# Output scales multiplied into the second weights by GpSimd, and attention's last stores awaited in the last stage

## The edit

The output scales are no longer applied to `y`. GpSimd multiplies each of the 16 chunks of the second weights by them in place, once, in the first group of tiles, and ScalarE's split of a chunk waits for that in the first group. In the attention stage SyncE no longer waits for the last stores before the stage ends; the last stage waits for them before it reads on or frees their buffers.

```diff
@@ phase_b, gpsimd
+            def scale_down(c):
+                if c >= LEAD:
+                    pool.wait_ge(w_loaded[c], 32)
+                pool.tensor_tensor(down_chunk(c), down_chunk(c), down_scale[:, :], ALU.mult).then_inc(down_scaled, 1)
+
+            pool.wait_ge(scale_done, 1)
+            for c in range(LEAD):
+                scale_down(c)
             pool.wait_ge(ab["xres_loaded"], 16 * B)
             pool.tensor_tensor(xres[:, :], tmp[:, :], xres[:, :], ALU.add).then_inc(x1_done, 1)
...
+            scale_down(2)
             pool.wait_ge(z_done, 1)
...
+            for c in range(3, 10):
+                scale_down(c)
             pool.wait_ge(head_loaded, 32)
...
             pool.tensor_tensor(head_scale, head_clip, half, ALU.pow).then_inc(head_scaled, 1)
+            for c in range(10, IC):
+                scale_down(c)
@@ phase_b, scalar
+                if g == 0:
+                    act.wait_ge(down_scaled, c + 1)
                 act.activation(wd[0][:, p, :], down_chunk(c), ACT.Copy).then_inc(wd_hi, 1)
@@ phase_b, vector
                 if c == IC - 1:
                     dve.wait_ge(x_loaded, 16 * g + 16)
-                    dve.wait_ge(scale_done, 1)
                     for k in range(TILES[g]):
                         dve.wait_ge(y_ready, first_tile[g] + k + 1)
-                        dve.tensor_tensor(y[k][:, :], y[k][:, :], down_scale[:, :], ALU.mult).then_inc(y_scaled, 1)
-                    for k in range(TILES[g]):
-                        dve.wait_ge(y_scaled, first_tile[g] + k + 1)
                         dve.tensor_tensor(xio[:, k, :], y[k][:, :], xio[:, k, :], ALU.add).then_inc(x_done, 1)
@@ phase_c_attention, sync
-            for i in range(2):
-                sp.wait_ge(x_stored[i], 16 * (TILES // 2))
-                sp.wait_ge(n_stored[i], 16 * (TILES // 2))
@@ phase_d, sync
                 if b % BPG == BPG - 1 and b // BPG + 3 < NG:
+                    for i in range(2):
+                        sp.wait_ge(qd["x3_stored"][i], 16 * (B * S // P // 2))
+                        sp.wait_ge(qd["n3_stored"][i], 16 * (B * S // P // 2))
@@ phase_d, scalar
             def output_weights_hi(n):
                 act.wait_ge(w_loaded["p"], 16)
+                for i in range(2):
+                    act.wait_ge(qd["x3_stored"][i], 16 * (B * S // P // 2))
+                    act.wait_ge(qd["n3_stored"][i], 16 * (B * S // P // 2))
```

More of the change, by code:

```diff
@@ L1110, in phase_b @@
         xt_loaded = [m.sem(f"xt_loaded{g}") for g in range(GROUPS)]
-        x_loaded, x_done, y_ready, y_scaled = (m.sem(n) for n in ("x_loaded", "x_done", "y_ready", "y_scaled"))
+        x_loaded, x_done, y_ready, down_scaled = (m.sem(n) for n in ("x_loaded", "x_done", "y_ready", "down_scaled"))
         x_stored = bq["x2_stored"]
@@ L1744, in phase_c_attention @@
         q_loaded, k_loaded, v_loaded = qd["q_loaded"], qd["k_loaded"], qd["v_loaded"]
-        x_loaded, x_stored, n_stored = ([m.sem(f"{n}{i}") for i in range(2)] for n in ("x_loaded", "x_stored", "n_stored"))
+        x_loaded = [m.sem(f"x_loaded{i}") for i in range(2)]
+        x_stored, n_stored = qd["x3_stored"], qd["n3_stored"]
         q_hi, q_split, k_hi, k_split, v_hi, v_split = (m.sem(n) for n in ("q_hi", "q_split", "k_hi", "k_split", "v_hi", "v_split"))
@@ L2595, in flamingo_layers @@
             }
-            for name in ("q_loaded", "k_loaded", "v_loaded"):
+            for name in ("q_loaded", "k_loaded", "v_loaded", "x3_stored", "n3_stored"):
                 qd[name] = [m.sem(f"{name}{i}") for i in range(RAW)]
```

## The computation

```python
x = x + jnp.tanh(g_ffn[0]) * _L0_ffn_ref(_layernorm(x, axis=-1), ...)

def _L0_ffn_ref(input, SU_ug, SU_dp, Wscale_ug, Wscale_dp, W_up, W_gate, W_down):
    x = fwht(x * SU_ug) / SCALE
    x_up = x @ W_up.T * (Wscale_ug[:INTER] * SCALE)
    x_gate = x @ W_gate.T * (Wscale_ug[INTER:] * SCALE)
    x = jax.nn.silu(x_gate) * x_up
    x = fwht(x * SU_dp) / SCALE
    x = x @ W_down.T * (Wscale_dp * SCALE)      # 2048 -> 512, then one scale for each output column
```

## Where the time went without the edit

| | |
|---|---|
| time, median of 3 runs | 2073.02 us (2071.93 to 2073.62) |
| profiled execution, its own time | 2075.35 us |
| span of the profile | 2073.6 us |
| TensorE (PE) busy | 2003.5 us, 97% |
| VectorE (DVE), ScalarE (ACT), GpSimd (POOL) busy | 60%, 56%, 40% |
| TensorE busy in 630 to 660, 660 to 700, 735 to 760 us | 30.00 of 30, 40.00 of 40, 25.00 of 25 us |
| granted clock of TensorE, 1070 to 1076, 1076 to 1082, 1082 to 1090 us | 0.69, 0.50, 0.93 |
| granted clock, 1780 to 1788, 1788 to 1794, 1794 to 1800 us | 0.85, 0.50, 0.84 |
| GpSimd's add of 112x512 float32 (L1223), starting at 601.63 us | 1.27 us |
| L1365 VectorE `y` times scales, 128x512, x14 | median 700 ns |

### Profiler output for the unedited kernel

The page is one execution under the profiler, slowest core; times in us unless marked ns, Lnnn a source line. Parts: engine busy times, 40 slices in busy tenths (PEclk is TensorE's granted clock), DMA queues, the critical chain, the costliest instruction groups (busy, mean ns, idle before and its releaser), DMA issues. The chain is left out here.

```text
span 2073.6 us, 37475 instructions
## 1 busy us (share of the span) xinstructions
PE 2003.5 (97%) x13368; PEld 1681.3 (81%) x13368; DVE 1239.8 (60%) x2346; ACT 1159.2 (56%) x3063; POOL 826.3 (40%) x997
## 2 busy tenths in 40 slices
PE   8999999999989999999989997899999999899998
PEld 6877777777768888898868886799999999778886
DVE  6766666666644553565445555666666666466665
ACT  5666666666643333353333445877777777355544
POOL 3525536445311000000004445888888878022222
PEclk9999999999999999999999998999999999999999
DMA  6436446454265210203003344333333332311001
GB/s 179 146 101 184 126 126 212 118 153 141 88 206 201 86 61 1 71 1 117 1 26 105 118 121 147 85 98 99 114 100 109 93 113 89 112 61 51 28 28 37
DMA packets 199368, 210.08 MB, mean 101 GB/s; under 512 B 65677, under 2 KB 139853, under 8 KB 198685
## 3 DMA queue, kind: packets, MB, share of 16 engines
q1 hardware_dynamic: 199197, 207.83, 33.1%
HBM read 128.13 MB, written 79.66 MB: 100 GB/s over the span
## 5 line engine op out<-in xcount | busy, mean ns | idle before, releaser
L1818 POOL TENSOR_TENSOR qd_rows<-qd_rows,c_rsum 112x375 f32<-112x375 f32 x256 | 202.2, 811 | 85.5 <-DVE c_rsum L1948 78.3
L1954 DVE TENSOR_TENSOR c_pT_lo<-c_turned,c_pT_hi 125x336 fp32r<-125x336 f32 x256 | 128.6, 503 | 131.0 <-ACT c_pT_hi L1893 130.9
L1884 ACT ACTIVATE qd_rows<-c_score,c_nmax 112x375 f32<-112x375 f32 x256 | 147.0, 574 | 86.8 <-DVE c_nmax L1943 86.8
L1262 ACT ACTIVATE b_silu<-b_gate,b_ug_scale 128x512 f32<-128x512 f32 (+1 forms) x64 | 40.7, 636 | 245.8 <-PE b_up L1384 245.8
L1323 DVE SCALAR_TENSOR_TENSOR b_hidden<-b_up,b_ug_scale,b_silu 128x512 f32<-128x512 f32 (+1 forms) x64 | 43.7, 683 | 198.2 <-ACT b_silu L1262 198.2
L518 ACT ACTIVATE a_probs<-a_score,a_nmax 112x375 f32<-112x375 f32 x256 | 144.5, 575 | 2.6 <-DVE a_nmax L678 2.6
L2232 POOL TENSOR_TENSOR f_probs<-f_probs,f_rsum 112x448 f32<-112x448 f32 x64 | 59.7, 933 | 214.7 <-DVE f_rsum L2353 214.7
L928 PEld LDWEIGHTS a_turned<-keep_ident,a_probs 112*125 112x125 f32 x768 | 111.0, 190 | 34.7 <-issue 22.5
L1943 DVE TENSOR_REDUCE c_nmax<-c_score 112x1 f32<-112x375 f32 x256 | 137.7, 538 | 0.4 <-PE c_score L2024 0.4
L928 PE MATMUL a_turned<-keep_ident,a_probs 112*125 112x112 f32 x768 | 134.4, 284 | 0.7 <-DVE a_pT L684 0.7
L1241 POOL TENSOR_TENSOR ab_zT<-ab_zT,keep_ln_eps 128x1 f32<-128x1 f32 x1 | 0.2, 190 | 310.5 <-DVE ab_zT L1352 310.5
(11 more groups left out here) (335 smaller groups left out, 6086.4 us busy)
## 6 DMA issues: line engine op xcount, KB each, us to landing
q<-q_qT SPq DMA_DIRECT2D x14, 1024.0 KB
qd_raws<-q SPq DMA_DIRECT2D x64, 224.0 KB, 4.1
k<-bq_raw SPq DMA_DIRECT2D x16, 752.0 KB, 4.1
qd_raws<-k SPq DMA_DIRECT2D x64, 188.0 KB, 2.9
v<-bq_raw SPq DMA_DIRECT2D x48, 250.0 KB
qd_raws<-v SPq DMA_DIRECT2D x64, 187.5 KB
bq_raw<-in_ctx_dram SPq DMA_DIRECT2D x15, 672.0 KB
wug<-a_ug_turned SPq DMA_DIRECT2D x32, 256.0 KB, 2.3
```

The source lines that it names most:

```text
L1818: pool.tensor_tensor(probs[:, n % AHEAD, :], probs[:, n % AHEAD, :], rsum[:, n % (2 * H):n % (2 * H) + 1].broadcast_to([S, T]), ALU.mult). ...
L1884: act.activation(probs[:, n % AHEAD, :], score[n % AHEAD][0:S, 0:T], ACT.Exp, bias=nmax[:, c:c + 1], accum_out=sums[:, c:c + 1]).then_inc( ...
L1954: dve.tensor_tensor(pT[1][:, t % 2, :, j, :], src, f32(pT[0][:, t % 2, :, j, :]), ALU.subtract).then_inc(pT_split, 1)
```

## On the chip

The edit hardly moved the run time (-0.31%).

| | before | after |
|---|---|---|
| time, median of 9 runs, taken side by side | 2073.2 us (2071.93 to 2076.15) | 2066.86 us (2066.4 to 2067.8) |
| ratio after / before, 95% interval | | 0.9969, 0.9961 to 0.9977 |
| profiled execution, its own time | 2075.35 us | 2067.8 us |
| span of the profile | 2073.6 us | 2066.1 us |

The kernel became faster by 6.4 us, with an interval of 4.8 to 8.1 us. One execution of the kernel before, beside the last experiment, took 8406.7 us and is left out.

What follows compares the result with a forecast made beforehand. TensorE, busy 97% of the span, was taken to bound the kernel, so only its few gaps could be won. 2.35 + 1.63 + 0.2 + 1.0 = 5.2 us gave 2067.9 us, range 2064.3 to 2071.4.

Steps and rivals of the forecast that it cites:

- The end of the feed-forward stage: Behind the last group, without VectorE's multiplications, additions, stores and barrier move up by about 2.35 us.
- The start of the third group: With half as wide steps, VectorE comes some 2.4 us earlier, so TensorE's whole 1.63 us wait goes.
- 0.2 at the second: At the second group's start in the feed-forward stage, about 0.2 us is won by VectorE being earlier.
- The end of attention: Before the last stage, the last store's landing leaves the path while the barrier stays: 1.0 us won.
- The added work is off the path: In the first group, GpSimd's 16 multiplications and its later residual add, with later weight loads, delay nothing.
- The rival: First group: ScalarE held up, TensorE loses 0.7 us at each of 16 steps, about 2079 us; slower given 0.05.
- The clock: Behind the feed-forward stage, shorter idling at 1070 may keep the clock from 0.50, winning up to 3 us more.

Runs made afterwards that it cites:

- the last experiment: Kernel before with GpSimd's 16 multiplications and ScalarE's waits for them added, all VectorE multiplications kept: 2074.42 us, ratio 1.0004 to the kernel before.
- the feed-forward part alone: Changed kernel with attention's waits for its last stores put back and the last stage's taken out: 2067.96 us, ratio 0.9967 to the kernel before.
- the store part alone: Kernel before with attention's waits for its last stores moved to the last stage, feed-forward functions unchanged: 2071.71 us, ratio 0.9986.

## Review

### Why the prediction was right, and which terms were off

The cause of the 6.4 us is that TensorE, busy 97% of the time, waits less. VectorE's multiplications of the output banks by the scales are gone, which takes 2.35 us out of the feed-forward stage, nearly all of it at its third group, and 2.4 us out of the gap behind the stage; and the landing of attention's last stores no longer delays the last stage, which is 1.8 us. That adds up to 6.5 us, read from one trace of each kernel. With the feed-forward part alone the kernel took 2067.96 us, with the store part alone 2071.71, where the kernel before took 2074.45 beside them.

- *The end of the feed-forward stage, forecast 2.35 us.* TensorE's gap went from 6.08 to 3.69 us. With the multiplications put back behind the last group alone it was 6.23 us. Right.
- *The start of the third group, forecast 1.63 us, and 0.2 at the second.* Right in mechanism; the first term was too small and the second too large. From one step's first matmul to the next step's, the third group's first step took 6.39 us and takes 4.26, and the step behind it took 4.36 and takes 4.26: 2.23 us. The second group's first step took 8.24 us and takes 8.16: 0.08 us. With the multiplications put back behind the second group alone, the two steps of the third group took 6.52 and 4.36 us, and the second group's first step stayed at 8.16. The forecast took TensorE's idle time of 1.63 us for the whole loss. Beside it, matmuls that follow one another overlap in the records (a group of four lasts 0.64 us and the next starts after 0.48), and that is lost where TensorE stops, 0.16 us; the first matmul behind the wait had 0.34 us to itself instead of 0.23; and VectorE, late, was late again with the split of the next weights, which cost 0.24 us in this step and 0.1 in the next.
- *The end of attention, forecast 1.0 us.* Right in mechanism, too small: 1.8 us. With this part alone the gap was 4.58 us too. From the end of the last store's issue to TensorE's first matmul it was 2.8 us, so the forecast left about 1.8 us to the barrier. It needs 1.0 (issue over at 1779.78, first matmul at 1780.81), and the rest of the old 2.8 us was the store's landing.
- *The added work is off the path.* Right. Added to the kernel before by itself, it took 0.9994 to 1.0013 of its time (the interval) and brought no wait of TensorE in the first group, though it made some of VectorE's operations there two to three times as long. The rival, that it costs 0.7 us at each of the first group's 16 steps, is excluded.
- *The clock, up to 3 us more if it does not fall.* It fell all the same. In the kernel after it was at full speed when TensorE began again at 1070.03. TensorE ran four matmuls until 1070.69 and idled again until 1072.14; the clock went to 0.50 at about 1071.3, in that second idle time, and came back at about 1078. Before, TensorE had begun at 1076.20 with the clock low, and it came back at 1082.5. When the clock falls differs between traces: with the multiplications put back behind the second group, and the same short gap of 3.70 us, it was low when TensorE began again. From TensorE's first matmul behind the gap to that of the next tile it took 9.7 to 10.5 us in the three traces with the short gap and 9.6 to 10.7 in the four with the long one. So the shorter gap neither saved the low clock nor visibly cost more of it.

The forecast sum was 5.2 us (2073.02 less 5.2 is 2067.8, where the prediction has 2067.9), and the places measured give 6.5. The range held the time because the two undersized terms were off by 0.6 and 0.8 us only.

The windows for the clock, of the kernel before from TensorE's restart (the granted clock is the third number from the end):

```profile
1076.20:1080.00 3.80, 2.34 (x7) 1.78 (x8) 0.91 (x2) 2.40 (x2) 0.00 (x0) 0.50 0.27 69
1080.00:1084.00 4.00, 4.00 (x13) 3.15 (x13) 2.86 (x3) 0.46 (x1) 0.74 (x2) 0.69 0.00 0
```

And of the kernel after, from the gap on:

```profile
1066.34:1070.03 3.69, 0.00 (x1) 0.01 (x1) 0.73 (x2) 0.00 (x0) 0.00 (x0) 1.00 0.65 246
1070.03:1074.00 3.97, 2.51 (x9) 1.92 (x10) 1.54 (x2) 2.40 (x2) 0.00 (x0) 0.66 0.24 66
1074.00:1078.00 4.00, 4.00 (x11) 3.13 (x10) 2.22 (x3) 0.36 (x1) 0.75 (x2) 0.50 0.00 0
```

TensorE's second start after, and its first start with the multiplications put back behind the second group, where the same four matmuls take 1.12 us and not 0.66:

```profile
1072.14 3.75 PE L1670 MATMUL q_q_bank<-bq_first,q_xT_hi 128*128 128x512 f32 x8 [1.46 <-issue]
```

```profile
1073.42 1.12 PE L1667 MATMUL q_x_bank<-keep_ident,bq_xn 128*128 128x128 f32 x4 [3.70 <-DVEq L1589]
```

What stays open: beside the kernel before at 2074.45 us the feed-forward part alone took 6.8 us less, while its shortened gaps add up to 4.7, and the store part alone took 2.9 us less for 1.8. The intervals (4.4 to 9.5, and 1.0 to 4.8) hold both, but the two parts together make 9.7 us where the whole change gave 6.4. The kernel before was at 2073.2 us when it was timed beside the changed kernel, 1.25 us faster, and the changed kernel was not timed again beside the parts; so the division of the gain rests on the gaps in the traces, and the times of the runs alone don't show it. Of the 7.5 us between the two profiled spans, 1.9 us lie ahead of the feed-forward stage, where nothing was changed; in the seven traces the stage's start is anywhere from 599.73 to 601.63 us. Behind the shorter gap the queries and attention took 705.5 to 706.2 us (three traces), behind the long one 704.9 to 706.0 (four); that is within the scatter.

### What to carry to other kernels

Where one engine is busy nearly all the time, look for its few gaps, and ask of each what ends last before it: VectorE's multiplications behind each group cost TensorE nothing behind the third group and 0.08 us behind the first, but 2.2 us behind the second, where the next steps were half as wide, and 2.4 us behind the last, where the stage ended. Here a factor of the output columns could go into the weights once, since GpSimd had room to do it ahead of their use. Price a wait by the distance between the starts of two steps with and without it, not by the recorded idle time. And let the landing of stores be awaited by whoever reuses their memory, and not at the end of the stage.

### What the runs showed of the hardware

VectorE's splits of operands in SBUF, with two inputs each, took longer while GpSimd multiplied in SBUF. In the timeline of the kernel after, the split that takes 0.68 us elsewhere took 2.17:

```profile
617.14 0.56 POOL L1236 TENSOR_TENSOR keep_rstd<-keep_ve,keep_neghalf 112x1 f32<-112x1 f32 x1
...
617.35 2.17 DVE L1342 TENSOR_TENSOR b_wd_lo<-bq_raw,b_wd_hi 128x512 fp32r<-128x512 f32 x1
...
617.67 1.30 POOL L1226 TENSOR_TENSOR bq_raw<-bq_raw,b_down_scale 128x512 f32<-128x512 f32 x1
```

GpSimd is done at 618.97 and VectorE at 619.52, 0.55 us later, so VectorE did nearly all of its work behind two GpSimd operations and not beside them. The second of these is recorded as starting 0.32 us behind VectorE's start, and still ended first. The Trainium skill says in "SBUF — State Buffer", Terms, that the two engines share a port pair by an exclusive lock, held for a whole instruction; the 2.17 us of this row agree.

The last stage took about 2 us more in traces where the clock fell once more. TensorE has an idle time of 1.28 us there, which ends between 2009 and 2017 us of the span, and the clock falls behind it in some traces and not in others. The kernel before:

```profile
2016.81 0.32 PE L2474 MATMUL f_score<-f_k_hi,f_q_hi 32*112 32x112 f32 x4 [1.28 <-DVE f_k_lo L2339]
```

```profile
2016.00:2020.00 4.00, 3.15 (x40) 2.54 (x41) 2.76 (x6) 1.17 (x7) 0.93 (x1) 0.72 0.00 0
2020.00:2024.00 4.00, 4.00 (x26) 3.00 (x24) 2.51 (x6) 2.77 (x14) 0.94 (x1) 0.85 0.00 0
```

The kernel with the store part alone:

```profile
2012.00:2016.00 4.00, 2.78 (x42) 2.27 (x43) 3.17 (x7) 1.55 (x7) 0.93 (x1) 1.00 0.00 0
2016.00:2020.00 4.00, 4.00 (x51) 3.27 (x51) 2.97 (x7) 2.66 (x14) 1.68 (x2) 1.00 0.01 4
```

The last stage took 285.3 to 286.2 us in the four traces that have this fall (the kernels before and after, the feed-forward part alone, the multiplications put back behind the last group), and 283.1 to 283.8 in the three that don't. The fall doesn't go with the change.
